# Attention and routed experts on one core: row maxima handled once a unit, with longer leads

**Trace summary.** How to read it: one execution, slowest core, us unless ns; L and a number is a source line. 1 busy time by engine, 2 the same in 40 slices (tenths; PEclk the granted TensorE clock), 3 DMA queues, 4 the chain that set the end, 5 groups by cost and what they waited for, 6 DMA issues and landing times.

```text
span 720.2 us, 19327 instructions
## 1 busy us (share of the span) xinstructions
PE 635.0 (88%) x6502; PEld 358.3 (50%) x6502; DVE 559.0 (78%) x1722; ACT 494.3 (69%) x1131; POOL 470.1 (65%) x957
## 2 busy tenths in 40 slices
PE   3569698997999999999999999999999349999993
PEld 2335354443455454544554545445444227767673
DVE  6647598995999999899999988998894205676775
ACT  2327477894988888889888888898888334354431
POOL 4513244657788888888888888886676712554546
PEclk9659899998999999999999999999999769999997
DMA  5693668955467776494685664845721122433321
GB/s 123 162 205 119 131 176 210 233 193 113 128 127 188 203 146 160 105 202 134 125 189 139 143 162 106 183 134 108 189 49 35 31 67 61 114 101 102 96 84 39
DMA packets 144177, 95.73 MB, mean 133 GB/s; under 512 B 12100, under 2 KB 139933, under 8 KB 144080
## 3 DMA queue, kind: packets, MB, share of 16 engines
q1 hardware_dynamic: 138944, 85.82, 49.9%
q0 software_dynamic: 4096, 7.81, 3.5%
q10 hardware_dynamic: 1040, 0.87, 0.4%
HBM read 47.70 MB, written 45.74 MB: 130 GB/s over the span
## 4 chain that ended last, share of the span: by engine, by line
PE 55%; DVE 21%; issue 7%; DMA 6%; SPq 5%; POOL 3%; ACT 2%; POOLq 0%; ACTq 0%; DVEq 0%
DVE mx L1034 12%; PE ps_o L614 11%; PE ps_b L587 8%; PE ps_a L1480 7%; PE ps_a L569 4%; PE ps_b L1474 4%; PE ps_m L645 2%; PE ps_f L528 2%; PE ps_m L660 2%; PE ps_f L523 2%; PE ps_f L518 2%; SPq L351 2%; PE ps_a L1474 2%; PE ps_f L1474 2%; PE ps_m L639 2%
## 5 line engine op out<-in xcount | busy, mean ns | idle before, releaser
L1034 DVE TENSOR_REDUCE mx<-ps_a 128x2 f32<-128x512 f32 (+1 forms) x576 | 359.7, 650 | 60.1 <-PE ps_a L569 58.3
L838 ACT ACTIVATE prob<-ps_b 128x512 f32<-128x512 f32 (+1 forms) x576 | 298.9, 572 | 74.5 <-PE ps_b L587 73.3
L587 PE MATMUL ps_b<-qs,ks 59*128 59x256 bf16 (+1 forms) x1152 | 190.6, 271 | 12.8 <-DMA qs<-mT 5.6
L569 PE MATMUL ps_a<-ks,qs 56*128 56x256 bf16 (+1 forms) x1152 | 188.6, 274 | 13.4 <-DMA ks<-stack 11.2
L614 PE MATMUL ps_o<-prob,vp 128*32 128x256 f32 (+1 forms) x2304 | 172.0, 383 | 0.4 <-ACT prob L838 0.4
L587 PEld LDWEIGHTS ps_b<-qs,ks 59*128 59x128 bf16 x1152 | 80.7, 95 | 103.9 <-ACT prob L838 50.4
L1624 POOL DMA_INDIRECT out<-res,dest x64 | 62.3, 973 | 75.8 <-DVE res L1597 60.7
L1324 POOL DMA_INDIRECT routed<-row,slot x64 | 67.2, 1050 | 35.1 <-issue 25.9
L569 PEld LDWEIGHTS ps_a<-ks,qs 56*128 56x128 bf16 x1152 | 75.9, 96 | 25.6 <-DMA ks<-stack 12.0
L614 PEld LDWEIGHTS ps_o<-prob,vp 128*32 128x32 f32 x2304 | 49.7, 109 | 57.9 <-issue 49.7
L1480 PE MATMUL ps_a<-w_sb,prob 128*128 128x128 f32 x512 | 61.4, 280 | 2.1 <-ACT prob L1532 2.1
(11 more groups left out here) (153 smaller groups left out, 1039.8 us busy)
## 6 DMA issues: line engine op xcount, KB each, us to landing
stack<-part SPq DMA_DIRECT2D x36, 384.0 KB, 3.9
qs<-stack SPq DMA_DIRECT2D x72, 192.0 KB
ks<-stack SPq DMA_DIRECT2D x72, 192.0 KB
stack<-part SPq DMA_DIRECT2D x36, 256.0 KB, 3.8
stack<-part SPq DMA_DIRECT2D x36, 128.0 KB, 3.8
routed<-empty SPq DMA_DIRECT2D x8, 520.0 KB, 6.2
rows_sb<-routed SPq DMA_DIRECT2D x16, 260.0 KB, 3.8
xt<-x SPq DMA_DIRECT2D x16, 256.0 KB
```

What stands on the lines that cost most here:

```text
L569: ins = nc.tensor.matmul(ps_a[:, n % 3, qt * S:qt * S + keys.stop - keys.start], qs[half, b, hp, qt * P:(qt + 1) * P], ks[half, b, hp, key ...
L587: ins = nc.tensor.matmul(ps_b[:, 1 - e, kt * n:(kt + 1) * n], ks[half, u % STACKS, hp, kt * P:(kt + 1) * P], qs[half, u % STACKS, hp, quer ...
L838: nc.scalar.activation(prob[:, hp, half * n:(half + 1) * n], ps_b[:, half, 0:n], ACT.Exp).then_inc(exp_done, 1)
L1034: nc.vector.reduce_max(mx[:, u % 2, :, col], ps_a[:, n % 3].rearrange("p (t k) -> p t k", t=2)[:, :, 0:k], axis=AX).then_inc(max_done, 1)
```

**Timings so far.**

| what | value |
|---|---|
| median of three | 724.46 us (724.17 to 726.23) |
| profiled execution, its own time | 722.03 us |
| its span | 720.2 us |
| TensorE busy | 635.0 us, 88% |
| VectorE busy | 559.0 us, 78% |
| ScalarE busy | 494.3 us, 69% |
| GpSimd busy | 470.1 us, 65% |
| mean granted TensorE clock | 0.945 |

**Task.**

```python
xl = layer_norm(x, ln_l); xg = layer_norm(x, ln_g)       # x: (32, 256, 128) f32
for i in range(0, B, WINDOW):   # WINDOW 40, B 32: one pass
    local[:span, i:end] = _mha(xl[:span, i:end], xl[:span, start:end], xl[:span, start:end], wl_in, ..., 16)
for i in range(0, B, CHUNK):    # CHUNK 50: one pass over all 32 sequences
    glb[i:i + CHUNK] = _mha(xg[i:i + CHUNK], ..., wg_in, ..., 16)
x = layer_norm(x + local + glb)
def _mha(q, k, v, ...):         # 16 heads of 8
    s = einsum('bqhd,bkhd->bhqk', qh, kh)
    a = softmax(s, axis=-1)     # exp(s - row maximum) / its sum
    return einsum('bhqk,bkhd->bqhd', a, vh) @ w_out.T + b_out
# experts: each token to the first argmax of its 8 logits, at most 1024 tokens each
hidden = relu(expert_in @ W1 + b1); out = (hidden @ W2 + b2) * gate
x = layer_norm(x + out)
```

**Change tried.** The sixteen maxima of a unit are split, turned, copied and placed in one go, at the place of the former first half; the leading maxima run 14 head pairs ahead instead of 10. The third pair is projected before the loop (`AHEAD` 3, with `OPEN` 2 for the pairs that use their own banks), eight buffers hold `vp` instead of six. A stack is loaded three units ahead in every unit, and stored two units sooner. The routed rows are cleared in units 1 to 6 and two more at the start of the global ones, and the first expert weights are loaded in two steps.

```diff
--- before.py
+++ after.py
...
 U = LU + B
-AHEAD = 2
-LEAD = 10
+AHEAD = 3
+OPEN = 2
+VBUF = 8
+LEAD = 14
 TERMS = 6
 STACK = TERMS * DH
...
     ks = sb("ks", [P, STACKS, NH // 2, S], BF16)
-    vp = sb("vp", [P, 6, 2, NH, 32])
+    vp = sb("vp", [P, VBUF, 2, NH, 32])
     prob = sb("prob", [P, 8, 2 * 2 * S])
     mx = sb("mx", [P, 2, 2, NH])
-    mrest = sb("mrest", [P, 2, 2, 8])
-    mpart = sb("mpart", [P, 2, 2, 2, 3, 4], BF16)
-    mT = sb("mT", [24, 2, S], BF16)
+    mrest = sb("mrest", [P, 2, NH])
+    mpart = sb("mpart", [P, 2, 2, 3, NH // 2], BF16)
+    mT = sb("mT", [3 * NH, S], BF16)
     oT = sb("oT", [P, 2 * S])
     rden = sb("rden", [P, 4, 8])
...
     mT_ready = sem("mT_ready")
-    max_rows = [sem("max_rows0"), sem("max_rows1")]
+    max_rows = sem("max_rows")
     scores = sem("scores")
     exp_done = sem("exp_done")
...
 
-        def place_max(u, half):
-            sp.wait_ge(mT_ready, 2 * u + half + 1)
+        def place_max(u):
+            sp.wait_ge(mT_ready, u + 1)
             for e in range(2):
-                at = HALF * e + MAXROW
-                sp.dma_start(qs[at:at + 3, u % STACKS, 4 * half:4 * half + 4, :],
-                             mT[12 * e:12 * e + 12, half, :]).then_inc(max_rows[half], 16)
+                at, k = HALF * e + MAXROW, 3 * NH // 2
+                sp.dma_start(qs[at:at + 3, u % STACKS], mT[k * e:k * e + k, :]).then_inc(max_rows, 16)
 
         def store_y(u):
...
         def step(u):
             p = first_pair(u)
-            if there(u):
-                place_max(u, 1)
-            if u % 2 == 0 and 2 < u + 2 < U:
-                load_stack(u + 2)
-            if u == 0:
-                load_stack(3)
+            if u + 3 < U:
+                load_stack(u + 3)
             if routes(u - 3):
                 store_o1(u - 3)
...
             if there(u + 1):
-                place_max(u + 1, 0)
-            if u % 2 == 0 and 3 < u + 3 < U:
-                load_stack(u + 3)
+                place_max(u + 1)
             if p is not None and p + 2 < NPAIR:
                 load_x(p + 2)
-            if u % 2 == 1 and u + 3 < U:
-                store_stack(u + 3)
-                store_stack(u + 4)
-            if LU - 1 <= u < LU + 4:
-                clear_routed(2 * (u - LU) + 1 if u > LU - 1 else 0)
-            if LU <= u < LU + 3:
-                clear_routed(2 * (u - LU) + 2)
-            if u == LU + 8:
-                tail.first_weights(sp)
+            if u == 0:
+                store_stack(4)
+                store_stack(5)
+            if u % 2 == 1 and u + 5 < U:
+                store_stack(u + 5)
+                store_stack(u + 6)
+            if 1 <= u < 7:
+                clear_routed(u - 1)
+            if LU <= u < LU + 2:
+                clear_routed(u + 2)
+            if u in (LU + 8, LU + 11):
+                tail.first_weights(sp, (u - LU - 8) // 3)
 
         load_x(0)
...
             sp.dma_start(c[name][:], src).then_inc(last_loaded, 16)
-        place_max(0, 0)
+        load_x(4)
         load_stack(2)
+        place_max(0)
         for u in range(U + 3):
             step(u)
...
         def exp_pass(u, hp, e, kt):
...
             if kt == 0:
-                if e == 1 and hp % 4 == 0:
-                    pe.wait_ge(max_rows[hp // 4], 32 * (u + 1))
+                if e == 1 and hp == 0:
+                    pe.wait_ge(max_rows, 32 * (u + 1))
                 if e == 1 and u == 0 and hp == 0:
...
                 last = nc.tensor.matmul(ps_o[32 * j:32 * j + 32, col:col + n],
-                                        vp[:, u % 6, kt, 4 * q + j, :],
+                                        vp[:, u % VBUF, kt, 4 * q + j, :],
                                         prob[:, hp, at:at + n],
                                         start=(q % 2 == 0 and kt == 0), stop=(q % 2 == 1 and kt == 1))
...
 
-        def turn_max(u, half):
-            pe.wait_ge(max_split, 2 * u + half + 1)
+        def turn_max(u):
+            pe.wait_ge(max_split, u + 1)
             for qt in range(2):
-                last = nc.tensor.transpose(ps_m_bf[0:24, qt * P:(qt + 1) * P],
-                                           mpart[:, half, qt].rearrange("p e a g -> p (e a g)"), c["ident_bf"][:])
+                last = nc.tensor.transpose(ps_m_bf[0:3 * NH, qt * P:(qt + 1) * P],
+                                           mpart[:, qt].rearrange("p e a g -> p (e a g)"), c["ident_bf"][:])
             last.then_inc(max_turned, 1)
 
         def turn_o(u):
...
                     p_v(u - 1, 3, 0)
-                if there(u):
-                    pe.wait_ge(mT_ready, 2 * u + 1)
-                    wait(pe, y_ready, u - 1)
-                    if routes(u - 3):
-                        pe.wait_ge(logits_read, batch(u - 3) + 1)
-                    turn_max(u, 1)
             if hp == 1:
                 if there(u - 1):
...
                 if routes(u - 3):
-                    if there(u):
-                        pe.wait_ge(mT_ready, 2 * u + 2)
-                    else:
-                        pe.wait_ge(y_ready, min(u - 1, U))
+                    pe.wait_ge(y_ready, min(u - 1, U))
+                    pe.wait_ge(logits_read, batch(u - 3) + 1)
                     count_tokens(u - 3)
                 if first is not None:
...
                     else:
-                        pe.wait_ge(mT_ready, 2 * u + 2)
+                        wait(pe, y_ready, u - 1)
+                        pe.wait_ge(mT_ready, min(u + 1, U))
                     turn_o(u - 1)
             if hp == 3:
...
                     else:
-                        pe.wait_ge(mT_ready, 2 * u + 2)
-                    turn_max(u + 1, 0)
+                        pe.wait_ge(mT_ready, u + 1)
+                    turn_max(u + 1)
                 if first is not None:
                     project_in(first, "q", 0)
...
                 if there(u + 1):
-                    pe.wait_ge(mT_ready, 2 * u + 3)
+                    pe.wait_ge(mT_ready, u + 2)
                 elif not there(u - 1) and routes(u - 3):
                     pe.wait_ge(counts_copied, batch(u - 3) + 1)
...
                 turn_bv()
+                turn_x(OPEN, 0)
+                turn_x(OPEN, 1)
             if n == 3:
                 project_bv()
-            if n == 6:
+                project_in(OPEN, "q", 0)
+                project_in(OPEN, "q", 1)
+            if n == 7:
+                project_in(OPEN, "k", 0)
+                project_in(OPEN, "k", 1)
+            if n == 10:
                 pe.wait_ge(bo_ready, 1)
-                turn_max(0, 0)
+                turn_max(0)
+        project_in(OPEN, "v", 0)
+        project_in(OPEN, "v", 1)
         for u in range(U + 3):
             for hp in range(8):
...
             wait(act, v_cleared, 3)
-            if p >= AHEAD:
-                wait(act, pv_done, 4 * (2 * p + h - 5))
+            if p >= OPEN:
+                wait(act, pv_done, 4 * (2 * p + h + 1 - VBUF))
             src = banks(p)["v"][:, 2 * h * D:2 * (h + 1) * D].rearrange("p (k u g j d) -> p (k u) g j d", k=2, u=2, g=2, j=4)
-            dst = vp[:, (2 * p + h) % 6].rearrange("p k (u g j) w -> p (k u) g j w", g=2, j=4)
+            dst = vp[:, (2 * p + h) % VBUF].rearrange("p k (u g j) w -> p (k u) g j w", g=2, j=4)
             for g in range(2):
                 last = nc.scalar.copy(dst[:, :, g, :, 16 * g:16 * g + DH], src[:, :, g])
...
 
-        def copy_max(u, half):
-            act.wait_ge(max_turned, 2 * u + half + 1)
-
-            wait(act, max_rows[half], 32 * u)
-            nc.scalar.copy(mT[:, half, :], ps_m_bf[0:24, 0:S]).then_inc(mT_ready, 1)
+        def copy_max(u):
+            act.wait_ge(max_turned, u + 1)
+
+            wait(act, max_rows, 32 * u)
+            nc.scalar.copy(mT[:], ps_m_bf[0:3 * NH, 0:S]).then_inc(mT_ready, 1)
 
         def copy_o(u):
...
                 exponential(u, 0)
-                copy_max(u, 1)
             if second is not None:
                 first_part_k(second)
...
             if there(u + 1):
-                copy_max(u + 1, 0)
+                copy_max(u + 1)
             if second is not None:
                 place_v(second, 0)
...
         copy_bv()
-        copy_max(0, 0)
+        scale_shift(OPEN)
+        first_part_q(OPEN)
+        first_part_k(OPEN)
+        copy_max(0)
+        second_part(OPEN)
+        place_v(OPEN, 0)
+        place_v(OPEN, 1)
         for u in range(U + 3):
             step(u)
...
 
-            if e == 0 and hp % 4 == 0:
-                wait(dve, max_split, 2 * u - 3 + hp // 4)
+            if e == 0 and hp == 0:
+                wait(dve, max_split, u - 1)
             k = P if is_local(u) else S
-            col = 8 * (hp // 4) + 4 * e + hp % 4
+            col = NH // 2 * e + hp
             nc.vector.reduce_max(mx[:, u % 2, :, col],
                                  ps_a[:, n % 3].rearrange("p (t k) -> p t k", t=2)[:, :, 0:k], axis=AX).then_inc(max_done, 1)
...
         def fill(u, hp, e):
...
```

(75 more changed lines are left out.)

**Forecast.** The prediction took TensorE to set the pace in the global units. From 724.5 us it took 7.6 for the turning, added 1 for the opening and took 5 for stacks and projections: 713 us, range 704 to 721.

**Outcome.** New time over old: 0.985, so faster.

The kernel after takes 713.15 us (median of four, 712.02 to 716.04) against 725.35 us (724.17 to 726.85) before: 12.2 us less, a ratio of 0.985 over the executions (the two medians alone give 0.983), 95% interval 0.982 to 0.987. The profiled execution of before took 722.03 us, less than any of those four times, with a span of 720.2; that of after took 713.15 us, with a span of 711.4.

A forecast was written before the change was run, and what follows sets the result against it.

The forecast's parts named there:

- TensorE work taken out: Global units: one turning of the maxima less frees 0.21 us of TensorE in each of 36 units, 7.6 us gained.
- the routed rows cleared sooner: Clearing of the routed rows: doing it sooner should cost nothing on the chain; no gain was counted.
- +1 us for the opening: Opening: exponentials start about 5 us later, but without the second wait of 3.98 us, a loss of some 1 us.
- -5 us for the stacks and projections: Stack load of 4.25 us asked for a unit earlier and hidden, third pair's projections in idle time: some 5 us gained.
- a second wait of 3.98 us: Opening: the wait before the second placing, landing at 51.59, was to vanish as the whole first unit waits for one placing.
- GpSimd will not make TensorE wait for the larger split: Every unit: with lead 14 the sixteen maxima are ready one pair into the unit, so GpSimd should not delay TensorE.
- the strongest rival: GpSimd brings the unit's chain 0.3 us late to the fourth head pair: 36 units lose 11 us, 729 us; slower 0.08.

**Why the time was foretold and its two largest reasons were wrong.**

The prediction said 713 us and 713.15 us were measured, but that is luck: it booked 7.6 us for TensorE work taken out, which gave nothing, and nothing for the routed rows cleared sooner, the main cause of the gain. Its +1 us for the opening was +7.2 to +7.5, and its -5 us for the stacks and projections came to about -10 (6.9 us up to unit 7 and 3.2 us in the last units). Units are counted here from 0 (0 to 3 local, 4 to 35 global), and the mark of a unit is the start of ScalarE's copy of its output `oT`.

- **That TensorE sets the pace of the global units, so that one turning less (two transposes of the row maxima) gives 0.21 us in each, 7.6 us: wrong.** A pair of global units in the middle took 28.77 us before and 28.79 us after. With two transposes and a ScalarE copy put back at the same place it took 28.78 us; with 0.20 us of VectorE work added in each unit it took 29.19 us, and the kernel 720.26 us instead of 713.15. So in the first head pairs of a unit, where both were added, VectorE sets the pace, though over the pair it is 92% busy and TensorE 97%. TensorE's 0.21 us turned into a wait for VectorE. The timelines of TensorE show it at the first products of the values, which stand once in a pair: before, after, and after with the two transposes put back.

```profile
355.24 1.13 PE L518 MATMUL ps_f<-wqkv_sb,xg 128*128 128x128 f32 x8 [0.18 <-DVE rest L1006]
```

```profile
348.28 1.13 PE L517 MATMUL ps_f<-wqkv_sb,xg 128*128 128x128 f32 x8 [0.40 <-DVE rest L1012]
```

```profile
350.14 1.13 PE L520 MATMUL ps_f<-wqkv_sb,xg 128*128 128x128 f32 x8 [0.19 <-DVE rest L1035]
```

  The wait for VectorE's remainder of the keys grew from 0.18 to 0.40 us, and is 0.19 us with the transposes back; the product comes at the same point of the pair each time: 15.93 us into it before (355.24 - 339.31), 15.95 us after (348.28 - 332.33), 15.94 us with them back (350.14 - 334.20). VectorE stood in the same order before and after. In the kernel after there are, from 344.77, four maxima, each 0.67 to 0.69 us from the next with a small operation between, then the remainder at 347.39, with no idle time.

```profile
344.77 0.69 DVE L1040 TENSOR_REDUCE mx<-ps_a 128x2 f32<-128x512 f32 x1
345.38 0.17 DVE L1107 TENSOR_TENSOR mask<-pri,pmax 128x16 bf16<-128x16 f32 x1
345.46 0.69 DVE L1040 TENSOR_REDUCE mx<-ps_a 128x2 f32<-128x512 f32 x1
...
347.39 0.74 DVE L1012 SCALAR_TENSOR_TENSOR rest<-ps_f,bqk_sb,part 128x512 f32<-128x512 f32 x1
```

- **That clearing the routed rows sooner costs nothing on the chain, with no gain booked for it either: wrong on both sides, and it is the main cause of the gain.** In the kernel before the first scatter on GpSimd waited 5.76 us for the last clearing to land; the split of the next maxima stood behind it, TensorE idled 5.11 us, and then ran at 1.2 GHz for some 6 us. This one unit, unit 8, took 22.94 us and its like 15.26. With the clearing sooner and nothing else changed the kernel took 716.7 us instead of 723.1; with the clearing put back late in the kernel after it took 719.95 instead of 713.15. The second difference is one between two groups of executions; with each kernel set against the kernel before run beside it, it is 8.7 us. So 6 to 9 of the 12.2 us are this wait, net of the 1.2 to 1.6 us that the sooner clearing costs from unit 1 to unit 7; the rest of the change, 3.6 us from 716.7 to 713.15, was never taken apart. The waits of TensorE before the change listed 5.1 us for GpSimd's split as a single event:

```profile
PE ps_m L624 <- POOL mpart L1262: 5.1, 1, 5.1
```

  A single long wait should have been followed back before anything was multiplied by 36. The Trainium skill ("TensorE: Matmul & The Clock Gate", section "HAM oscillation — how this bites in real kernels") says that a long enough wait makes the clock fall and that the work after it starts at the lower one; the trace agrees, with a granted clock of 0.50 behind the 5.11 us.
- **That the exponentials start 5 us later but lose a second wait of 3.98 us, together +1 us: wrong in size, and in the second part also in its mechanism.** They start 8.3 us later, as the placing lands at 53.75 instead of 45.46: it is issued 6.5 us later and takes 1.8 us longer to land. At the mark of unit 0 the kernel after is still 7.2 us behind (5.7 to 8.7 in the four traces of kernels with the new order), so only some 1 us came back. The second wait was the transfer's time, and TensorE had other work during it; in the kernel before it waited for this placing only 0.15 us:

```profile
51.64 0.28 PE L587 MATMUL ps_b<-qs,ks 59*128 59x128 bf16 x1 [0.15 <-DMA qs<-mT]
```

- **That the stack load that was waited for is hidden, and projections move into idle time, some 5 us: right in direction, too small, and the place was incomplete.** The stretch from the mark of unit 1 to that of unit 2 takes the lag back from 7.5 to 1.2 us (19.21 us became 12.91), and at unit 7 the kernel after is 0.6 us behind. The rest is paid out at the end: the units without projections come two sooner, units 30 and 31 took 28.55 us and take 25.97, and all of the last six units give 3.2 us. That part was read in the traces and not tried alone, because the longer lead needs the stacks sooner and these need the projections sooner. Both steps stand alike in the traces of all four kernels with the new order: 12.60 to 13.68 us for the first, 74.45 to 75.26 us instead of 77.66 for the last six units.
- **That GpSimd will not make TensorE wait for the larger split: right.** No wait for the split of the maxima stands among TensorE's waits after, and the 0.3 us a unit that the strongest rival feared did not come.

The sum by the traces: +0.6 to unit 7, -7.9 in unit 8, 0 in units 9 to 29, -3.2 in units 30 to 35, +1.7 in the experts, together -8.8 us of span. The other 3.4 us of the 12.2 between the medians stand in neither trace. Why the experts take 1.7 us longer stays open. TensorE is busy 128.0 us there on both sides, and the kernel before with nothing but the clearing moved, whose experts have the program of the kernel before, took 160.2 us for them against 159.2, so some 1 us of it comes without a change there.

**What to carry to other kernels.**

When several engines are above 90%, a busy share does not name the one that sets the pace: look which wait ends last at the very place where work is taken out, and if in doubt add 0.2 us to either engine. Before a per-unit saving is multiplied by the number of units, compare one unit in the middle with its neighbours and account for every odd one: here one unit in 36 was 7.7 us longer, and it held most of the gain. Moving work off a wait has its own price, here 1.2 to 1.6 us ahead of the 7.7 us gained. A DMA that nobody is in a hurry for can stop an engine whose next work in program order feeds another; clearings, defaults and other work without inputs belong where nothing queues behind them.

**What the runs showed of the hardware.**

A wait of 5.11 us cost 7.7 us, as TensorE ran the work behind it at 1.2 GHz for some 6 us: 168 matmuls took 17.57 us of busy time and 14.84 without the wait. A VectorE addition of 128x128 f32 lists 0.28 us and holds the engine for 0.20 us, and a maximum over 128x512 f32 lists 0.69 and holds it for about 0.61, so the listed times of neighbours overlap and their sum is above the pace that they set.
